# A vision-transformer encoder with hand-ordered engine lists: new step lists, the table load at the step that needs it, maxima transposed over 128 columns, image loads issued by ScalarE

## The chip, the cores and the metric

The kernel runs on one core of one Trainium2 chip, in one launch. The metric is the device time of a run in microseconds. The kernel before took 6340.61 us, the median of three runs (6319.35, 6340.61 and 6342.98).

## The reference

The input is 128 images of 3 x 224 x 224. They are cut into patches of 16 x 16; with a class token that makes 197 tokens of 128 channels an image. After that come four transformer layers, one sequence-mixing block and one block of experts:

```python
tok = patches @ conv_w + conv_b
h = concatenate([cls, tok], axis=1) + pos_embed
for i in range(4):
    y = layernorm(h, ln1_w[i], ln1_b[i])
    q, k, v = split_heads(y @ qkv_w[i] + qkv_b[i])       # 8 heads of 16
    o = softmax(q @ k.T * scale) @ v
    h = h + (merge_heads(o) @ proj_w[i] + proj_b[i])
    y = layernorm(h, ln2_w[i], ln2_b[i])
    y = gelu(y @ fc1_w[i] + fc1_b[i])                    # 256 wide
    h = h + (y @ fc2_w[i] + fc2_b[i])
h = layernorm(h, norm_w, norm_b)
# then: h = layernorm(h + gelu(long_convolution(layernorm(h) @ Win) @ Wout) + h)
#       h = layernorm(h + expert_of_argmax(h)), 8 experts of 128 -> 256 -> 128
```

## The kernel before

The change lies in the encoder, which runs from about 105 us to 5590 us of the profiled execution. After it come the mixing and the experts, which the change leaves alone; `u` and `ho`, two results of the encoder, are stored in HBM for them.

**Work units.** Two images are a pair (394 columns of tokens). Four pairs are in flight: two groups, and in each a pair 0 and a pair 1. A loop of 16 iterations (`ITERS`) takes four new pairs each time. An iteration has eight rounds. In a round one group does the first half of a layer (norm, q, k, v, row maxima of the scores) and the other group the second half (scores, exponential, weighted values, projection, feed-forward). New images enter in rounds 0 and 1, which have more to do: `emb` is the image product, `varn`, `xcz`, `varz`, `u` the final norm and the norm behind it of the pair that leaves.

**Order.** Each engine plays a list of steps written out by hand, one list for each of the rounds 0, 1 and 2 (`FIRST_ROUND`, `SECOND_ROUND`, `THIRD_ROUND`) and one for rounds 3 to 7 (`ROUND`). A step is a name, a pair and sometimes a number; `~` says that it belongs to the round before. So `~neg-1` is the transposition of the maxima of pair 1 from the last round. An engine does its list in order; it waits on semaphores where a step needs another engine's result, a free bank of PSUM or a landed DMA. `LAST` plays the parts of the lists that finish the last images after the loop.

**The steps that matter here.**
- TensorE: `b-p-n` are the matmuls for the maxima (line 836), `c-p-n` the scores (line 849), `w-p-n` the weighted values (line 868), all others dense products (lines 878 and 886). `b` and `c` share two slots of the PSUM tile `psA` in turn: a unit waits for the reader of the unit two before it. Dense products take the two banks of `psD` in turn.
- `neg` (line 938): four small matmuls transpose the maxima `nmax`, 8 columns at a time, into `psD`. `nmt` (line 1045, ScalarE) copies them to `nmT`, and `negd` (line 788, SyncE) writes them by DMA into the last row of the stacked queries `qst`. Scores of the pair wait for it.
- ScalarE: `exp` (line 989), `sq..`, `ln..` and `rs..` for the norms (lines 955, 960, 965), `lnd` and `rd` for the softmax denominators, `qhi` and `khi` (line 1025) the high halves of q and k, `oa` (line 1031), `gea` and `geb` the Gelus (line 1050). Gelu needs another activation table than the logarithms and exponentials. A table load is placed before a Gelu where the table is not the Gelu one; line 1053 loads the norm table directly after a Gelu whenever the next step that needs a table is of the norm kind.
- VectorE: `red` (line 1117) takes the maxima, `qlo` and `klo` (line 1177) the low halves, `fadd` and `padd` (line 1105) add to h, `on` (line 1189) divides.
- SyncE: `qsave`, `ksave` (line 773) write q and k to HBM; `stack` reads them back with six DMAs into `qst` and `kst` (lines 780, 784); `hod` and `ud` (lines 753, 763) store `ho` and `u`; `embd` (line 769) loads the next images once `emb` has read the old ones.
- Before the loop VectorE clears tiles (lines 1087 to 1096); all engines wait for it by `SET_UP`.

Of the kernel before, what the change touches and what calls it, by code (L numbers as in the profile page):

```python
# [73 lines left out]
def steps(text):  # L74
# [30 lines left out]
        ~fc1a-0 ~b-1-6 ~neg-0 ~b-1-7 ~fc2-0 ~w-1-3 ~b-1-1 varn-0 ~v-1 c-0-2 c-0-3 ~proj-1 ~b-1-2 xcz-0 emb-0 varz-0  # L105
        ~b-1-4 ~b-1-5 ~var2-1 c-0-0 var1-0 u-0 ~b-1-3 ~b-1-0 ~fc1a-1 ~fc1b-1 w-0-1 c-0-1 ~fc2-1 ~neg-1 c-0-7 w-0-0
# [1864 lines left out]
```

## Time and profile before

| | |
|---|---|
| median of three runs | 6340.61 us |
| the profiled execution | 6308.26 us, span 6306.4 us |
| mean granted TensorE clock | 0.956 |
| TensorE busy | 5607.0 us |
| ScalarE busy | 4771.4 us |
| VectorE busy | 4241.6 us |
| one iteration of the loop | 333.5 us, 16 of them |

A row of the waits says which engine and tile waited for which engine or DMA, for how many microseconds in total and in how many records. A row of the timeline merges neighbouring instructions of one kind; in brackets stands how long the engine had been idle before and what released it. The granted clock is a share of 2.4 GHz.

### The profile page before, as it was taken

The page shows a single profiled execution, that of the slowest core. Times are in us where ns is not written, and L with a number is a line of the kernel's source. Part 1 is how long each engine was busy: PE and PEld are TensorE (multiplying, and loading weights), DVE is VectorE, ACT ScalarE, POOL GpSimd, SP SyncE. Part 2 cuts the span into 40 slices and gives each one's busy share as a digit, 9 for nine tenths or more (in the row PEclk, how much of TensorE's full clock was granted, in tenths as well). Part 3 has the DMA queues.
Part 4 walks back from the last instruction along what each step waited for, and adds up shares of the span by engine and source line. Part 5 has one row for each costly group of instructions (what it writes and reads, how often), then busy time and mean ns, then how long its engine had stood idle before and what let it go on. Part 6 is the DMA issues. An engine that isn't in the chain of part 4 may idle for free. (4 is left out here: it accounts for less than half of the span.)

```text
span 6306.4 us, 133555 instructions
## 1 busy us (share of the span) xinstructions
PE 5607.0 (89%) x42444; PEld 3168.8 (50%) x42444; DVE 4241.6 (67%) x8477; ACT 4771.4 (76%) x8082; POOL 836.2 (13%) x929
## 2 busy tenths in 40 slices
...
GB/s 60 94 62 96 66 88 68 87 73 71 89 74 79 69 90 66 94 64 90 70 91 68 76 79 75 87 75 81 69 92 64 94 64 96 77 107 109 81 222 180
DMA packets 548812, 541.40 MB, mean 86 GB/s; under 512 B 53933, under 2 KB 518184, under 8 KB 538855
## 3 DMA queue, kind: packets, MB, share of 16 engines
...
## 5 line engine op out<-in xcount | busy, mean ns | idle before, releaser
L1117 DVE TENSOR_REDUCE nmax<-psA 69x4 f16<-69x788 f32 (+1 forms) x2058 | 1984.9, 972 | 772.8 <-PE psA L836 723.9
L989 ACT ACTIVATE prob<-psA 69x788 f32<-69x788 f32 (+1 forms) x2064 | 1651.4, 820 | 406.3 <-PE psA L849 302.4
L849 PE MATMUL psA<-qst,kst 65*128 65x197 f16 (+1 forms) x8256 | 1035.5, 255 | 218.9 <-DMA qst<-nmT 96.3
L1074 POOL TENSOR_TENSOR keo<-ksp,half_s 128x394 f16<-128x394 f16 x512 | 421.6, 846 | 4999.6 <-ACT ksp L1025 4999.6
L849 PEld LDWEIGHTS psA<-qst,kst 65*128 65x128 f16 (+1 forms) x8256 | 693.9, 107 | 738.4 <-issue 389.0
L868 PE MATMUL psO<-prob,vals 128*32 128x197 f32 (+1 forms) x16512 | 923.6, 342 | 13.0 <-ACT prob L989 1.9
L836 PE MATMUL psA<-keo,qsp 32*128 32x394 f16 (+1 forms) x4112 | 680.3, 346 | 95.9 <-issue 45.0
L836 PEld LDWEIGHTS psA<-keo,qsp 32*128 32x128 f16 (+1 forms) x4112 | 204.0, 98 | 924.5 <-issue 610.0
L868 PEld LDWEIGHTS psO<-prob,vals 128*32 128x32 f32 (+1 forms) x16512 | 438.6, 111 | 318.6 <-issue 170.5
L878 PE MATMUL psD<-sq,mean_s 128*128 128x394 f32 x1302 | 578.5, 527 | 11.0 <-ACT sq L955 10.9
L960 ACT ACTIVATE rstd<-psD,eps_s 128x394 f32<-128x394 f32 x651 | 380.2, 584 | 172.9 <-PE psD L878 171.8
L878 PE MATMUL psD<-y,fc_s 128*128 128x394 f32 x1038 | 480.5, 552 | 1.7 <-DVE usb L1163 0.2
L878 PE MATMUL psD<-y,qkv_s 128*128 128x394 f32 x1024 | 443.5, 517 | 1.6
L878 PE MATMUL psD<-gl,fc_s 128*128 128x394 f32 x1040 | 422.5, 530 | 12.4 <-ACT gl L1050 2.3
L1050 ACT ACT_TABLE_LOAD x275 | 352.8, 1283 | 66.4 <-issue 37.2
L1101 DVE TENSOR_TENSOR y<-h,rstd 128x394 f32<-128x394 f32 x583 | 337.9, 580 | 83.8 <-ACT rstd L965 83.2
L1050 ACT ACTIVATE gl<-psD,bias_s 128x394 f32<-128x394 f32 x519 | 304.5, 590 | 99.2 <-PE psD L878 92.8
L965 ACT ACTIVATE rstd<-rstd 128x394 f32<-128x394 f32 x651 | 335.1, 529 | 14.5
L1053 ACT ACT_TABLE_LOAD x260 | 333.6, 1283 | 4.7
L886 PE MATMUL psD<-qkv_s,y 128*128 128x128 f32 (+1 forms) x2056 | 308.6, 298 | 24.0 <-ACT nmT L1045 24.0
L955 ACT ACTIVATE sq<-h 128x394 f32<-128x394 f32 x583 | 304.7, 523 | 26.8 <-DVE h L1105 26.8
L878 PE MATMUL psD<-patches,conv_s 128*128 128x392 f32 x768 | 286.7, 526 | 34.7 <-DMA patches<-x 34.7
...
## 6 DMA issues: line engine op xcount, KB each, us to landing
...
kst<-qk_dram SPq DMA_DIRECT2D x1028, 98.5 KB, 3.3
...
qk_dram<-ksp SPq DMA_DIRECT2D x256, 197.0 KB, 2.4
qk_dram<-qsp SPq DMA_DIRECT2D x256, 197.0 KB, 2.9
wpk<-wp SPq DMA_DIRECT2D x106, 321.0 KB
xin<-xs_dram SPq DMA_DIRECT2D x106, 132.0 KB
...
```

The costliest lines, as they stand in the source:

```text
L836: last = pe.matmul(psA[0:tn, m, half, 0:2 * TOK], qsp[p][rows, 0, b * TOK + t0:b * TOK + t0 + tn], keo[p][rows, b, :, :], start=True, stop ...
L849: last = pe.matmul(psA[0:tn, m, j // 2, (j % 2) * TOK:(j % 2 + 1) * TOK], kst[s][p][0:ONE_ROW + 1, 4 * g + j, b * TOK + t0:b * TOK + t0 + tn],
L868: last = pe.matmul(psO[32 * j:32 * j + 32, g, b * TOK:(b + 1) * TOK], sta[0:tn, b, t, c0 + 32 * j:c0 + 32 * j + 32], prob[0:tn, (2 * n + t ...
L878: last = pe.matmul(ps[:, 0:m.shape[1]], w, m, start=(i == 0), stop=(i == len(weights) - 1))
L960: evacs(act.activation(into[p][:, :], ps[:, 0:N], ACT.Ln, bias=eps_s[:, 0:1]), at, r, step, p)
L965: act.activation(into[p][:, :], into[p][:, :], ACT.Exp, scale=-0.5).then_inc(rstd_done, 1)
L989: act.activation(prob[0:tn, n % 4, :, :].rearrange("p (a c) n -> p a c n", c=2), psA[0:tn, slot_of(at, r, ("c", p, n)), :, 0:2 * TOK].rear ...
L1050: evacs(act.activation(gl[p][:, j, :], ps[:, 0:N], ACT.Gelu, bias=bias_s[:, l2, 3 + j:4 + j]), at, r, d, p)
L1053: act.preload_act_table_set(NORM_SET)
L1074: last = pool.tensor_tensor(keo[p][:, :, e, :], ksp[p][:, 0, :].rearrange("p (b t) -> p b t", b=IMG), half_s[:, e:e + 1].unsqueeze(2).to_b ...
L1101: dve.tensor_tensor(into[p][:, :], source, inverse[p][:, :], ALU.mult).then_inc(y_done, 1)
L1117: dve.tensor_reduce(nmax[p][0:tn, b, t, 4 * g:4 * g + 4].rearrange("p (a c) -> p a c", c=2), psA[0:tn, slot_of(at, r, ("b", p, n)), :, 0:2 ...
```

## The change

- All lists are new: `FIRST_ROUND`, `SECOND_ROUND`, `THIRD_ROUND` and `ROUND`, on TensorE, ScalarE, VectorE and SyncE. The steps are the same but for `embd`. More steps of pair 0 and 1 now stand at the end of their own round instead of at the start of the next.
- ScalarE loads the norm table in front of the first norm step after a Gelu instead of behind the Gelu.
- `embd` is gone from SyncE; ScalarE issues the load of the next images behind its step `sq1` in rounds 0 and 1.
- `nmax` gets 160 columns (before: 32), and `neg` uses 128-column slices of it (each starting at the 8 columns that it needs) as weights, so that the matmuls write 128 rows of `psD`; `nmt` reads 8 of them as before.
- Six memsets fewer run before the loop.

The core of the diff; of the lists only `ROUND` and SyncE's second round are shown:

```diff
-SET_UP = 39
+SET_UP = 33
...
 SECOND_ROUND = {
...
     "SP": steps("""
-        ~hod-0 ~ksave-1 ~negd-0 ~ud-1 ~embd-0 ~qsave-1 ud-0 ~embd-1 ~stack-1 ~hod-1 ~negd-1 ksave-0 qsave-0 stack-0"""),
+        ~hod-1 ~hod-0 ~negd-0 ~ksave-1 ~ud-0 ~qsave-1 ~stack-1 ~negd-1 ksave-0 ~ud-1 qsave-0 stack-0"""),
...
 ROUND = {
     "PE": steps("""
-        ~b-1-7 ~fc1b-0 ~neg-0 ~b-1-1 ~b-1-4 ~fc2-0 ~v-1 c-0-2 c-0-3 ~proj-1 c-0-1 var1-0 ~b-1-6 c-0-0 ~var2-1 ~b-1-2
-        w-0-1 ~b-1-3 w-0-0 ~fc1a-1 ~b-1-0 ~fc1b-1 k-0 ~b-1-5 c-0-7 ~fc2-1 ~neg-1 c-0-4 c-0-5 q-0 c-0-6 w-0-2 b-0-4
-        c-1-0 w-0-3 c-1-3 v-0 c-1-2 c-1-1 var1-1 b-0-6 w-1-1 b-0-2 w-1-0 c-1-6 proj-0 c-1-7 b-0-1 q-1 c-1-4 var2-0
-        b-0-0 c-1-5 k-1 b-0-5 w-1-3 b-0-3 fc1a-0 b-0-7 w-1-2"""),
+        ~b-1-4 ~fc2-0 c-0-2 ~v-1 c-0-1 c-0-3 ~proj-1 var1-0 c-0-0 ~b-1-2 ~var2-1 ~b-1-3 w-0-0 w-0-1 ~b-1-5 ~b-1-0
+        ~fc1a-1 ~fc1b-1 ~b-1-6 k-0 ~fc2-1 c-0-7 c-0-5 ~neg-1 v-0 c-0-4 q-0 c-0-6 w-0-2 b-0-4 c-1-0 w-0-3 c-1-3
+        var1-1 c-1-2 b-0-6 b-0-2 w-1-1 c-1-1 c-1-7 proj-0 c-1-6 q-1 b-0-1 b-0-0 w-1-0 c-1-4 var2-0 b-0-5 k-1 c-1-5
+        b-0-7 fc1b-0 b-0-3 w-1-2 b-1-7 w-1-3 neg-0 fc1a-0 b-1-1"""),
     "ACT": steps("""
-        ~geb-0 ~nmt-0 ~lnd-1 ~rd-1 sq1-0 exp-0-2 exp-0-3 exp-0-1 ~sq2-1 ln1-0 exp-0-0 ~ln2-1 ~rs2-1 rs1-0 ~gea-1
-        ~geb-1 khi-0 exp-0-7 ~nmt-1 exp-0-4 exp-0-5 qhi-0 exp-0-6 sq1-1 oa-0 exp-1-0 exp-1-3 exp-1-2 exp-1-1 lnd-0
-        rd-0 ln1-1 rs1-1 exp-1-6 exp-1-7 sq2-0 qhi-1 exp-1-4 ln2-0 rs2-0 exp-1-5 khi-1 gea-0 oa-1"""),
+        ~rd-1 exp-0-2 sq1-0 exp-0-1 exp-0-3 ~sq2-1 exp-0-0 ln1-0 ~ln2-1 ~rs2-1 rs1-0 ~gea-1 ~geb-1 khi-0 exp-0-7
+        ~nmt-1 exp-0-5 exp-0-4 qhi-0 exp-0-6 oa-0 sq1-1 exp-1-0 exp-1-3 exp-1-2 lnd-0 ln1-1 rd-0 rs1-1 exp-1-1
+        exp-1-7 exp-1-6 sq2-0 qhi-1 exp-1-4 ln2-0 rs2-0 khi-1 exp-1-5 geb-0 oa-1 nmt-0 gea-0 lnd-1"""),
     "DVE": steps("""
-        ~red-0-3 ~red-0-7 ~red-1-7 ~ob-1 ~red-1-1 ~swap-1 ~fadd-0 ~red-1-4 ~on-1 ~vcp-1 ~padd-1 ~red-1-6 ~red-1-2
-        ~y2-1 ~red-1-3 y1-0 ~red-1-0 ~red-1-5 klo-0 ~fadd-1 red-0-4 qlo-0 ob-0 vcp-0 swap-0 red-0-6 on-0 red-0-2
-        y1-1 padd-0 red-0-1 qlo-1 red-0-0 y2-0 red-0-5 klo-1"""),
+        ~red-1-4 ~fadd-0 ~on-1 ~vcp-1 ~padd-1 ~red-1-2 ~red-1-3 ~y2-1 ~red-1-5 y1-0 ~red-1-0 ~red-1-6 klo-0 ~fadd-1
+        vcp-0 qlo-0 red-0-4 ob-0 swap-0 red-0-6 red-0-2 on-0 y1-1 padd-0 red-0-1 red-0-0 qlo-1 red-0-5 y2-0 klo-1
+        red-0-7 red-0-3 red-1-7 ob-1 swap-1 red-1-1"""),
...
     "SP": steps("""
-        ~negd-0 ~stack-1 ksave-0 ~negd-1 qsave-0 stack-0 ksave-1 qsave-1"""),
+        ~stack-1 ksave-0 ~negd-1 qsave-0 qsave-1 stack-0 negd-0 ksave-1"""),
 }
...
-FIRST_USED = ("qsp", "psA", "psO", "y1", "y2", "gl", "first", "keo",)
+FIRST_USED = ("qsp", "y1", "gl", "heads", "dens", "keo",)
...
-            nmax = two("nmax", [P, IMG, 2, HEADS], F16)
+            nmax = two("nmax", [P, 3 * IMG * 2 * HEADS + P // 2], F16)
...
-                        elif step == "embd":
-
-                            ready(sp, at, r, "emb", p)
-                            sp.sem_inc(ho_seen, 1)
-                            sp.dma_start(patches[p][:, :, :], x_next[bass.ds(at.it, 1), 2 * r + p].rearrange(
-                                "a p k n -> (a p) k n")).then_inc(patches_in[p], 16)
...
-                                    last = pe.matmul(ps[0:HEADS, c0:c0 + tn], nmax[p][0:tn, b, t, :], idh_s[0:tn, 0:tn],
+                                    h0 = HEADS * (2 * b + t)
+                                    last = pe.matmul(ps[:, c0:c0 + tn], nmax[p][0:tn, h0:h0 + P], idh_s[0:tn, 0:tn],
                                                      start=True, stop=True)
...
+                def table_left(steps, i):
+
+                    for r, x in (BODY["ACT"] + steps[:i])[::-1]:
+                        if x[0] in ("gea", "geb"):
                             return "gelu"
-                        if step in NORM_STEPS:
+                        if x[0] in NORM_STEPS:
                             return "norm"
...
+                        if step in NORM_STEPS and table_left(steps, i) == "gelu":
+                            act.preload_act_table_set(NORM_SET)
...
                             square(sq1, p, h[s][p][:, :])
+                            if 0 <= r < 2:
+
+                                act.dma_start(patches[p][:, :, :], x_next[bass.ds(at.it, 1), 2 * r + p].rearrange(
+                                    "a p k n -> (a p) k n")).then_inc(patches_in[p], 16)
...
-                            if next_table(steps, i) == "norm":
-                                act.preload_act_table_set(NORM_SET)
```

## Rows read from the trace of the kernel before

**Rows 1.** The page, part 1: busy time of each engine.

```profile
PE 5607.0 (89%) x42444; PEld 3168.8 (50%) x42444; DVE 4241.6 (67%) x8477; ACT 4771.4 (76%) x8082; POOL 836.2 (13%) x929
```

**Rows 2.** Waits of TensorE: waited for, us in total, times, longest.

```profile
PE psA L849 <- DMA qst<-nmT: 96.3, 112, 1.8
PE psD L938 <- DVE ksp L1177: 65.2, 112, 0.6
PE psA L849 <- DMA kst<-qk_dram: 47.8, 14, 4.3
PE psA L836 <- issue: 45.0, 12, 3.9
PE psD L878 <- DMA patches<-x: 34.7, 16, 3.3
```

**Rows 3.** Timeline of TensorE, its three long stalls in one iteration.

```profile
443.71 0.34 PE L836 MATMUL psA<-keo,qsp 32*128 32x394 f16 x2 [3.71 <-DVE nmax L1117]
...
509.23 5.70 PE L878 MATMUL psD<-patches,conv_s 128*128 128x392 f32 x12 [2.31 <-DMA patches<-x]
...
533.14 0.84 PE L849 MATMUL psA<-qst,kst 65*69 65x197 f16 x4 [3.45 <-DMA kst<-qk_dram]
```

**Rows 4.** Windows: busy PE, PEld, DVE, ACT, POOL; then PEclk, DMA share, GB/s.

```profile
506.00:509.00 3.00, 0.92 (x2) 0.00 (x0) 1.20 (x2) 1.44 (x3) 0.00 (x0) 0.50 0.28 92
509.00:512.00 3.00, 2.77 (x4) 1.51 (x5) 0.00 (x0) 0.22 (x1) 0.00 (x0) 0.50 0.01 3
...
527.00:530.00 3.00, 2.60 (x27) 1.28 (x25) 0.50 (x1) 2.83 (x5) 1.56 (x2) 1.00 1.07 191
...
533.00:536.00 3.00, 2.86 (x24) 1.68 (x25) 1.02 (x2) 0.47 (x1) 0.00 (x0) 0.50 0.16 52
536.00:539.00 3.00, 3.00 (x15) 2.72 (x14) 0.88 (x4) 1.33 (x3) 0.00 (x0) 0.50 0.09 25
```

**Rows 5.** Timeline of SyncE's DMA issues in the same iteration.

```profile
501.37 0.38 SPq L769 DMA_DIRECT2D patches<-x  x1
...
519.99 1.00 SPq L763 DMA_DIRECT2D u_dram<-usb  x2
...
526.43 1.25 SPq L784 DMA_DIRECT2D kst<-qk_dram  x2
```

**Rows 6.** Timeline of TensorE, the stalls of a later round and the next one's start.

```profile
664.99 0.53 PE L849 MATMUL psA<-qst,kst 65*69 65x197 f16 x4 [0.23 <-ACT prob L989]
...
673.24 1.12 PE L886 MATMUL psD<-qkv_s,y 128*128 128x128 f32 x8 [0.30 <-ACT nmT L1045]
675.16 0.85 PE L849 MATMUL psA<-qst,kst 65*128 65x197 f16 x8 [0.80 <-DMA qst<-nmT]
...
687.11 0.34 PE L938 MATMUL psD<-idh_s,nmax 128*8 128x128 f16 x4 [0.59 <-DVE ksp L1177]
...
711.71 0.85 PE L849 MATMUL psA<-qst,kst 65*128 65x197 f16 x8 [0.80 <-DMA qst<-nmT]
```

**Rows 7.** Timeline of ScalarE in the same round.

```profile
671.32 1.28 ACT L1053 ACT_TABLE_LOAD   x1
672.61 0.49 ACT L1045 ACTIVATE nmT<-psD 8x394 f16<-8x394 f32 x1
```

**Rows 8.** The page, part 5: the exponentials (busy us, mean ns, idle before).

```profile
L989 ACT ACTIVATE prob<-psA 69x788 f32<-69x788 f32 (+1 forms) x2064 | 1651.4, 820 | 406.3 <-PE psA L849 302.4
```

**Rows 9.** Groups by form: weight loads of 8 and of 128 columns.

```profile
L849 PEld LDWEIGHTS psA<-qst,kst 65*128 65x128 f16 x4128 | 336.4, 99 | 410.8 <-issue 251.7 <-DVE nmax L1117 95.6 <-ACT prob L989 27.9
...
L878 PEld LDWEIGHTS psD<-sq,mean_s 128*128 128x128 f32 x1302 | 202.6, 193 | 68.0 <-ACT sq L955 20.0 <-issue 19.8
...
L938 PEld LDWEIGHTS psD<-idh_s,nmax 69*8 69x8 f16 x516 | 44.8, 87 | 1.3
```

**Rows 10.** Timeline of VectorE before the loop.

```profile
95.00 2.11 DVE L1095 MEMSET psA<- 128x512 f32 x4
```

**Rows 11.** The page, part 6: DMA issues, KB each, median us to landing.

```profile
kst<-qk_dram SPq DMA_DIRECT2D x1028, 98.5 KB, 3.3
```

More of the change, by code:

```diff
@@ L88 @@
+        ~b-1-5 ~b-1-6 ~fc1a-1 ~fc1b-1 w-0-1 ~b-1-0 c-0-6 u-0 var1-0 c-0-4 c-0-5 ~neg-1 ~fc2-1 c-0-7 q-0 k-0 w-0-2
+        w-0-3 c-1-0 c-1-3 varn-1 c-1-2 v-0 c-1-1 c-1-7 w-1-1 b-0-4 xcz-1 emb-1 varz-1 b-0-6 c-1-6 proj-0 w-1-0 b-0-2
+        b-0-1 var1-1 u-1 c-1-4 c-1-5 var2-0 b-0-0 b-0-5 k-1 q-1 b-0-7 w-1-2 fc1b-0 b-0-3 b-1-7 fc1a-0 w-1-3 neg-0"""),
     "ACT": steps("""
-        ~geb-0 ~nmt-0 ~lnd-1 sqn-0 ~rd-1 exp-0-2 lnn-0 rsn-0 exp-0-1 sqz-0 exp-0-0 ~sq2-1 lnz-0 sq1-0 rsz-0 exp-0-3
-        ~ln2-1 ~rs2-1 ln1-0 rs1-0 ~geb-1 ~gea-1 khi-0 exp-0-4 ~nmt-1 exp-0-5 sqn-1 qhi-0 exp-0-6 lnn-1 exp-0-7 rsn-1
@@ L91 @@
-        exp-1-2 oa-0 exp-1-3 exp-1-0 sqz-1 lnd-0 rd-0 lnz-1 rsz-1 exp-1-1 sq1-1 exp-1-7 sq2-0 exp-1-6 ln1-1 rs1-1
-        ln2-0 rs2-0 exp-1-5 khi-1 exp-1-4 qhi-1 geb-0"""),
+        ~rd-1 sqn-0 exp-0-2 lnn-0 rsn-0 exp-0-1 exp-0-3 exp-0-0 ~sq2-1 ~ln2-1 ~rs2-1 sqz-0 lnz-0 rsz-0 sq1-0 ~gea-1
+        ~geb-1 exp-0-6 ln1-0 rs1-0 exp-0-4 ~nmt-1 exp-0-5 exp-0-7 sqn-1 khi-0 qhi-0 oa-0 exp-1-0 exp-1-3 lnn-1
+        exp-1-2 rsn-1 exp-1-1 exp-1-7 lnd-0 rd-0 sqz-1 lnz-1 rsz-1 exp-1-6 sq1-1 sq2-0 ln1-1 rs1-1 exp-1-4 exp-1-5
@@ L99 @@
     "SP": steps("""
-        ~negd-0 ~stack-1 ~negd-1 ksave-0 ud-0 qsave-0 stack-0"""),
+        ~stack-1 ~negd-1 ksave-0 qsave-0 stack-0"""),
 }
@@ L104 @@
     "PE": steps("""
[L105 to L109 removed]
+        ~fc2-0 ~b-1-1 ~b-1-4 ~v-1 varn-0 c-0-2 c-0-0 ~proj-1 c-0-3 xcz-0 c-0-1 ~var2-1 emb-0 varz-0 ~b-1-2 ~b-1-3
@@ L110 @@
+        w-0-1 ~fc1a-1 ~fc1b-1 ~b-1-6 ~b-1-0 u-0 var1-0 ~b-1-5 w-0-0 c-0-7 ~fc2-1 k-0 c-0-5 v-0 c-0-6 ~neg-1 c-0-4
+        varn-1 w-0-2 w-0-3 c-1-0 c-1-3 q-0 c-1-2 xcz-1 c-1-1 w-1-1 c-1-6 c-1-7 varz-1 w-1-0 b-0-4 b-0-2 emb-1 proj-0
+        b-0-6 c-1-4 u-1 var1-1 b-0-1 b-0-5 w-1-3 var2-0 b-0-0 q-1 k-1 c-1-5 b-0-7 fc1b-0 b-0-3 w-1-2 b-1-7 neg-0
+        fc1a-0"""),
     "ACT": steps("""
-        ~gea-0 ~nmt-0 ~oa-1 sqn-0 lnn-0 ~lnd-1 ~rd-1 rsn-0 exp-0-2 sqz-0 exp-0-3 ~sq2-1 lnz-0 rsz-0 sq1-0 ~ln2-1
@@ L112 @@
-        ~rs2-1 exp-0-0 ln1-0 ~gea-1 ~geb-1 exp-0-1 rs1-0 exp-0-7 ~nmt-1 sqn-1 khi-0 exp-0-6 exp-0-4 exp-0-5 lnn-1
-        qhi-0 rsn-1 exp-1-1 exp-1-0 exp-1-2 oa-0 exp-1-3 sqz-1 lnd-0 rd-0 exp-1-4 lnz-1 rsz-1 sq1-1 exp-1-6 sq2-0
-        exp-1-7 ln1-1 rs1-1 exp-1-5 ln2-0 qhi-1 rs2-0 khi-1 geb-0"""),
+        ~lnd-1 sqn-0 ~rd-1 lnn-0 rsn-0 exp-0-2 exp-0-0 ~sq2-1 exp-0-1 ~ln2-1 sqz-0 exp-0-3 ~rs2-1 lnz-0 rsz-0 ~gea-1
+        sq1-0 ~geb-1 ln1-0 rs1-0 exp-0-7 khi-0 exp-0-5 sqn-1 ~nmt-1 exp-0-4 exp-0-6 lnn-1 oa-0 rsn-1 exp-1-0 exp-1-3
```

60 lines of the change are left out of this document (26 added, 34 removed).

## The prediction

> **What bounds the kernel now.** I read the page's busy shares first: TensorE is busy 89% of the span, ScalarE 76%, VectorE 67% [rows 1]. So TensorE's order is the time, as long as nothing else is late. The second view is TensorE's waits. Few releasers make up its idle time: the DMA of the transposed maxima (112 waits, 0.86 us each), VectorE's low half of the keys (112, 0.58 us), the stacked keys (14, 3.4 us), the next images (16 records, 2.2 us), and "issue", the return to the top of the loop (12 records, 3.75 us) [rows 2]. The third view is the timeline of one iteration, 333.5 us of which there are 16. It has one stall of 3.71 us at the top, one of 2.31 us before the image product and one of 3.45 us before a score step [rows 3]; the reader sees that these three, once an iteration, are well over a third of the 24.4 us that its 34 stalls of 0.18 us or more add up to. The fourth is the granted clock around them: it is 0.50, which is the 1.2 GHz level, from 506 to 512 and from 533 to 539 [rows 4]. Such a stall is paid twice, once as a wait and once as matmuls at half speed.
>
> Why these two stalls exist is in SyncE's timeline [rows 5]. The load of the next images is issued at 501.37 and the product that reads it starts at 509.23 [rows 3]: it was issued 7.9 us ahead, and a load takes about that. SyncE then has `ud-0`, the store of u, next in its list, and sits on it until 519.99. Behind it stand the second image load and all six DMAs of `stack-1`, the last pair of which is issued at 526.43 and is done 5.5 us after its issue, at 533.1. So one waiting step in front of the queue makes both late.
>
> In the later rounds (three to seven, five an iteration, 80 in all) the pattern repeats every 36.55 us (675.16 to 711.71), with stalls of 0.80, 0.59, 0.30 and 0.23 us, 1.92 together [rows 6]. Two have one cause each. After the second Gelu ScalarE reloads the norm table for 1.28 us (671.32) and only then copies the maxima (672.61), although that copy needs no table; their DMA leaves after it, and the score step starts at 675.16, 2.1 us after the copy's end [rows 6, 7]. The 0.59 us is the same reload in front of `khi`, which VectorE's `klo` and then the bank of `neg` wait for.
>
> **The change part by part.** All terms are against the profiled execution, whose span is 6306.4 us and whose time is 6308.3 us; the three other runs have a median of 6340.6, 32 us more.
>
> *Image loads on ScalarE.* They leave right behind the square `sq1` of the same pair, some 35 us ahead of their reader instead of 7.9. The wait goes: 16 x 2.2 = 35 us [rows 2]. Of the half-clock stretch the busy part is lost half: 0.5 x (0.92 + 2.77) = 1.85 us, with its edges 2.2 us, x 16 = 35 us [rows 4]. Together 70 us. Bounds: 35 (another wait keeps the clock low) and 70.
>
> *SyncE's list in the second round.* `stack-1` now stands behind `~hod-1 ~hod-0 ~negd-0 ~ksave-1 ~ud-0 ~qsave-1`, all steps whose producers finished in the round before or right at its start; the waiting `ud-0` of the same round is gone from its front. The stall goes: 16 x 3.4 = 54 us [rows 2], and its half-clock stretch, 0.5 x (2.86 + 3.00) with the edge 3.3 us, x 16 = 53 us [rows 4]. Together 107 us; bounds 0 (it is late again for another reason) and 107.
>
> *Table load at the step that needs it, and ROUND.* In the new list ScalarE ends a round with `geb-0 oa-1 nmt-0 gea-0`, load, `lnd-1`. The copy of the maxima follows `neg` at once instead of behind the rest of a Gelu and a load, about 1.4 us earlier, which covers 0.80 and 0.30. `khi-0` goes ahead of the load, and `b-1-6` ahead of `k-0`, so `klo` is done while `fc2` and two score steps run on TensorE: 0.59 goes. What is late next: walking the new list with the durations of the rows (an exponential takes 0.82 us [rows 8]), score and maxima steps that reuse a PSUM slot two units later wait at four places: `b-0-2` for `exp-1-2` (0.4), `c-1-7` for `red-0-2` (0.15), `c-1-0` for `exp-0-6` (0.2), and `fc2-0` for `gea-0` (0.3); and one more score step stands directly before a maxima step, which costs about 0.2. That is 1.25 against 1.92. I take 0.6 us a round: 80 x 0.6 = 48 us. Bounds: 80 x 1.92 = 154 gained, and 80 x 0.6 = 48 lost if the new waits come on top of one that stays. The reload at the top of each iteration, hidden there behind TensorE's own 3.7 us, goes too: 0, and bounded by 16 x 1.28 = 20. ScalarE's issue of a load is 64 x 0.4 us (as on SyncE [rows 5]) = 26 us of an engine with a quarter of its time free: I take 5, bounds 0 and 26.
>
> *Maxima over 128 columns.* 1032 weight loads grow from 8 to 128 columns; the matmul's moving side is unchanged. 8 columns take 87 ns, the f16 load of 128 columns 99 ns [rows 9]: 12 ns x 1032 = 12 us if all of it were on the path, and it is fetched behind `fc2` or a score step. I take 5. The upper bound is the fp32 load of the same width, 193 ns: 106 x 1032 = 109 us. A gain is not excluded, through the clock; no row gives it a size, and I give it 0.
>
> The rule that speaks against this part is in the Trainium skill, TensorE: Matmul & The Clock Gate, section LDWEIGHTS: a load's time goes with its columns over 1.2 GHz, whatever the rows. By it the edit costs an estimated 100 ns x 1032 = 103 us. This case's rows disagree for f16, where 128 columns take 99 ns in all and 8 take 87 [rows 9], and the same page's section on Fast Weight Load says why a 128-column load that isn't fp32 may be quick. The measurement decides, and the sum stands without it.
>
> *Set-up.* The memsets of psA (2.11 us) and six of the same kind go, four small ones come; VectorE's memsets are what everyone waits for: 4 us gained [rows 10].
>
> *The loop's top.* Its 3.71 us stays, since all engines pay their return, and so do the slow matmuls behind it. The new lists put other steps there; walking them gives one wait of 0.45 us for `sqn-0` and one of 0.75 for `exp-0-1`, where the old had 0.3: 16 x 0.9 = 14 us lost.
>
> *Given back.* When a stall of 2 to 3 us goes in the first two rounds, the long norm chain there (square, mean, logarithm, exponential, product, twice over) had used it to catch up. I let a third of the 177 us come back as other waits: 59 us.
>
> Sum: -70 - 107 - 48 + 5 + 5 - 4 + 14 + 59 = -146. 6308 - 146 = 6162 for a run like the profiled one, and with the 32 us between it and the median 6194; I put the forecast at 6185 us, 2.5% faster.
>
> **Rivals.**
> 1. *Everything is kept.* Nothing is given back and the later rounds lose all four stalls: -70 - 107 - 154 - 4 = -335, 6005 us at the median; half way there is 6095. For it: TensorE is the only engine near its limit. Against: 16 exponentials, four table loads and the rest of a round's list are some 33 us of ScalarE in a round of 36, so it is the next bound [rows 7, 8].
> 2. *SyncE becomes late every round (slower).* The new ROUND puts `qsave-1` before `stack-0`; `qsave-1` needs the low half of q of the other pair, which by the walk is done 8.1 us before `c-0-2` starts. The stack's six issues end 3.8 us before it. Its last keys land 3.3 us after issue at the median [rows 11], but 5.5 in the stretch of [rows 5]. At 5.5 the score step is 1.7 us late, 128 times: 218 us, and where the clock falls as in [rows 4] half of that again, 327 - 146 = +180, 6520 us. From 4.9 us of landing on (1.1 us x 128) it eats the whole gain. For it: the margin is half a microsecond. Against: nothing else large is in flight there; the 5.5 was behind 1.2 MB of images.
> 3. *The stack stays late.* The image loads share the engines with it wherever they are issued. Then the 107 us stay and the rest of the gain is small: -70 - 48 + 20 = -98, and with 60 given back about -40, 6300 us. For it: the DMA share was 1.07 from 527 to 530, while both ran [rows 4]. Against: the loads now leave at other times.
> 4. *The wide loads cost their columns.* At 193 ns each the 109 us are on the path: -146 + 104 = -42, 6298 us. Against it the 99 ns.
> 5. *The table edit does nothing*, because the loads are placed elsewhere than written: the later rounds keep 1.92 us; -146 + 48 = -98, 6240 us.
>
> On rival 3 the Trainium skill, DMA: Bandwidth & Descriptors, section Issuing engines are not separate DMA queues, says that DMAs of all issuing engines run interleaved on the same 16 engines, and that another issuer saves only the issue time. The rows agree that the image load and the stack overlapped badly; what they show beside it is the order of SyncE's own list, a wait of 18 us that no DMA engine had a part in.
>
> **How the numbers follow.** Forecast 0.55, rival 1 0.17, rival 2 0.08, rival 3 0.08, rival 4 0.04, rival 5 0.08. The range of 8 in 10 goes from 6060, half of rival 1 and a little more, to 6305, where rivals 3 to 5 are inside and rival 2 is left out. The likeliest case alone is 6120 to 6250. Runs of this kernel differ by 0.4%, so 0.5% (6309 to 6372) is what can be told from no change. Faster: 0.85; within 0.5%: 0.07; slower: 0.08.
>
> **What would show it.** In the waits of TensorE the images' wait and that for the stacked keys should be gone or under 0.3 us each; in the windows of one iteration only one stretch at clock 0.50 should be left, behind the loop's top; the period of the later rounds should be 35.5 to 36.3 us; the copy of the maxima should start within 0.2 us of the matmul's end; the weight loads of the maxima should take about 100 ns. I am wrong if a score step of pair 0 waits for the stacked keys in every round, if the period stays at 36.5, or if new stretches at half clock appear in rounds that had none.

## The result and the profile after

| | before | after |
|---|---|---|
| median | 6341.80 us (6319.35 to 6361.40, 4 runs) | 5846.23 us (5840.23 to 5850.61, 4 runs) |
| profiled execution, span | 6306.4 us | 5844.3 us |
| mean granted clock | 0.956 | 0.974 |
| TensorE busy, and the rest of the span | 5607.0, 699.4 us | 5343.2, 501.1 us |
| one iteration, mean of fifteen | 338.1 us | 310.2 us |
| the second iteration, whose rows are shown | 339.2 us | 309.0 us |

The ratio is 0.9219 (95%: 0.9187 to 0.9251): 7.8% faster. The forecast was 6185 us, 2.5% faster, with a range of 6060 to 6305. The direction was right; the size lies far outside the range, and beyond rival 1 (6005 us) too.

One number ahead of the prediction has to be put right first: an iteration took 338.1 us before, not 333.5. That is the mean of fifteen, from the loop's first matmul (106.21) to the sixteenth top (5177.60); after, the two are at 102.53 and 4754.88. Single iterations before took 335 to 343 us; the one of [rows 3] took 339.2 (443.71 to 782.86). The loop holds nearly the whole gain: 16 x (338.1 - 310.2) = 446 us, against 462 of span.

The busy shares after, part 1 of the page, to be held against [rows 1]:

```profile
PE 5343.2 (91%) x42434; PEld 3150.1 (54%) x42434; DVE 4254.1 (73%) x8463; ACT 4678.6 (80%) x8062; POOL 835.6 (14%) x929
```

The same matmuls, fewer by only 10 records, fill 264 us less of TensorE's "busy" time. Idle time fell by 198. My sum had 88 us of busy time (the half-clock parts, 35 and 53) and took the rest of that column for fixed, while more than half of the gain lay in it.

TensorE's waits after, to be held against [rows 2] (waited for, us in total, times, longest):

```profile
PE psA L827 <- ACT prob L983: 64.2, 115, 0.6
PE psD L869 <- ACT gl L1048: 47.8, 97, 0.7
PE psD L877 <- issue: 43.4, 15, 3.3
...
PE psD L869 <- DVE y L1097: 14.4, 87, 0.8
...
PE psA L840 <- DMA kst<-qk_dram: 6.0, 14, 0.7
...
PE psA L840 <- DMA qst<-nmT: 2.3, 7, 0.6
```

The 96.3 us of the maxima's DMA are 2.3, the 47.8 of the stacked keys 6.0, and the images have no row. `klo`'s 65.2 are gone as well. In their place stand two new waits on ScalarE, for an exponential (`b-0-2`, line 827) and for the Gelu in front of `fc2`. The loop's top is as it was.

The timeline of TensorE through a later round and to the next one's start, every gap of 0.10 us or more, to be held against [rows 6]:

```profile
293.60 0.36 PE L827 MATMUL psA<-keo,qsp 32*69 32x394 f16 x2 [0.60 <-ACT prob L983]
...
302.07 0.93 PE L869 MATMUL psD<-y,fc_s 128*128 128x394 f32 x2 [0.16 <-DVE y L1097]
...
306.98 1.56 PE L869 MATMUL psD<-gl,fc_s 128*128 128x394 f32 x4 [0.49 <-ACT gl L1048]
...
327.83 0.36 PE L827 MATMUL psA<-keo,qsp 32*69 32x394 f16 x2 [0.60 <-ACT prob L983]
```

The named stalls come to 0.60 + 0.16 + 0.49 = 1.25 us a round, where the old round had 1.92. Yet the period is 34.23 us where it was 36.55 [rows 6]: 2.32 us shorter, not 0.67. The same two rounds as windows, in the columns of [rows 4]:

```profile
675.16:711.71 36.55, 33.96 (x285) 17.72 (x285) 27.48 (x48) 32.48 (x50) 3.29 (x4) 1.00 0.25 68
293.60:327.83 34.23, 32.86 (x284) 18.25 (x284) 27.76 (x47) 31.79 (x51) 3.29 (x4) 1.00 0.30 73
```

The first is before, the second after. TensorE's idle time in a round fell from 2.59 to 1.37 us. So 0.55 us more than the named stalls went in gaps too short for a row, and 1.10 us went in time that the trace calls busy in both.

ScalarE at the end of a round after, to be held against [rows 7]:

```profile
338.15 0.59 ACT L1048 ACTIVATE gl<-psD,bias_s 128x394 f32<-128x394 f32 x1
338.63 1.06 ACT L1029 ACTIVATE first_heads<-psO,half_s 128x394 f32<-128x394 f32 x2
339.75 0.49 ACT L1043 ACTIVATE nmT<-psD 8x394 f16<-8x394 f32 x1
340.49 0.59 ACT L1048 ACTIVATE gl<-psD,bias_s 128x394 f32<-128x394 f32 x1 [0.26 <-PE psD L869]
341.10 1.28 ACT L973 ACT_TABLE_LOAD   x1
342.39 0.53 ACT L1035 ACTIVATE dens<-dens 128x394 f32<-128x394 f32 x1
```

The maxima's copy (`nmT`) now stands between the Gelus and ahead of the load. Its matmul begins at 339.35 and takes 0.36, so the copy starts 0.04 us after it.

The windows of the iteration that begins at 412.42: the first 6 us after its top, then two later stretches. The columns are those of [rows 4].

```profile
412.40:418.40 6.00, 5.91 (x18) 3.42 (x18) 2.13 (x7) 1.06 (x2) 0.00 (x0) 0.52 0.55 129
418.40:430.00 11.60, 10.82 (x59) 5.71 (x60) 6.12 (x13) 7.24 (x13) 0.00 (x0) 1.00 0.02 6
430.00:446.00 16.00, 15.62 (x142) 9.70 (x142) 9.99 (x22) 15.40 (x25) 1.64 (x2) 1.00 0.30 102
```

Behind the loop's top TensorE still runs at 0.52 of 2.4 GHz, the 1.2 GHz level, and at the full clock after that. The iteration of [rows 3] had four such stretches, this one has one.

The whole trace is less tidy. Most later rounds after last 34.23 to 35 us, but 10 of the 80 last 35.9 to 36.4 us and have a stretch at the 1.2 GHz level of their own; before, none of the rounds of 36.4 to 36.5 us had one. One of the ten, the last wait ahead of the fall and the window behind it:

```profile
2225.03 0.35 PE L827 MATMUL psA<-keo,qsp 32*69 32x394 f16 x2 [0.60 <-ACT prob L983]
```

```profile
2226.40:2229.40 3.00, 3.00 (x14) 1.76 (x13) 1.61 (x4) 2.15 (x4) 0.00 (x0) 0.64 0.03 5
```

TensorE had idled for 0.60 us there, as it does at this step in the rounds that keep the clock too; in all ten the fall follows this wait. So the mean later round is 34.6 us and not 34.23; in e5, below, the mean is 35.3 and none has such a stretch.

A clock of 0.956 over 6306 us is 555 us at the 1.2 GHz level if the rest is at the full one ((1 - 0.956) / 0.5 x 6306); after, the same sum gives 304 us. At half speed half of what TensorE does in such time is lost, so the clock alone gave back an estimated 125 us at most, booked as busy.

### The profile page after: what moved, and what is told of

The parts are those of the page before. It is cut to its first block and busy times, and to the rows that moved or that the text cites. A ratio compares the mean times of both kernels' runs of the same rounds, so it can differ in the third digit from the quotient of the medians.

```text
span 5844.3 us, 133654 instructions
## 1 busy us (share of the span) xinstructions
PE 5343.2 (91%) x42434; PEld 3150.1 (54%) x42434; DVE 4254.1 (73%) x8463; ACT 4678.6 (80%) x8062; POOL 835.6 (14%) x929
## 5 line engine op out<-in xcount | busy, mean ns | idle before, releaser
L1114 DVE TENSOR_REDUCE nmax<-psA 69x4 f16<-69x788 f32 (+1 forms) x2054 | 1946.5, 970 | 286.5 <-PE psA L827 262.8
L983 ACT ACTIVATE prob<-psA 128x788 f32<-128x788 f32 (+1 forms) x2064 | 1628.7, 815 | 167.4 <-PE psA L840 133.5
L840 PE MATMUL psA<-qst,kst 65*128 65x197 f16 (+1 forms) x8256 | 1006.6, 251 | 54.6 <-ACT prob L983 18.6
L840 PEld LDWEIGHTS psA<-qst,kst 65*128 65x128 f16 (+1 forms) x8256 | 710.9, 105 | 595.0 <-issue 316.7
L859 PE MATMUL psO<-prob,vals 128*32 128x197 f32 (+1 forms) x16512 | 878.3, 335 | 3.2 <-ACT prob L983 0.6
L827 PE MATMUL psA<-keo,qsp 32*69 32x394 f16 (+1 forms) x4108 | 609.5, 345 | 64.2 <-ACT prob L983 64.2
L827 PEld LDWEIGHTS psA<-keo,qsp 32*69 32x69 f16 (+1 forms) x4108 | 183.8, 98 | 753.9 <-issue 479.9
L869 PE MATMUL psD<-y,fc_s 128*128 128x394 f32 x1036 | 442.8, 530 | 20.3 <-DVE y L1097 14.4
L869 PE MATMUL psD<-gl,fc_s 128*128 128x394 f32 x1040 | 410.5, 518 | 47.8 <-ACT gl L1048 47.8
L877 PE MATMUL psD<-qkv_s,y 128*128 128x128 f32 (+1 forms) x2056 | 288.2, 284 | 71.3 <-issue 43.4
L1182 DVE COPY vals<-psD 128x128 f32<-128x128 f32 (+1 forms) x1028 | 225.3, 280 | 164.0 <-PE psD L877 161.5
L973 ACT ACT_TABLE_LOAD x259 | 332.3, 1283 | 4.6
L1048 ACT ACT_TABLE_LOAD x259 | 332.3, 1283 | 4.5
L1048 ACT ACTIVATE gl<-psD,bias_s 128x394 f32<-128x394 f32 x518 | 302.7, 588 | 34.6 <-PE psD L869 24.7
```

The costliest lines, as they stand in the source:

```text
L827: last = pe.matmul(psA[0:tn, m, half, 0:2 * TOK], qsp[p][rows, 0, b * TOK + t0:b * TOK + t0 + tn], keo[p][rows, b, :, :], start=True, stop ...
L840: last = pe.matmul(psA[0:tn, m, j // 2, (j % 2) * TOK:(j % 2 + 1) * TOK], kst[s][p][0:ONE_ROW + 1, 4 * g + j, b * TOK + t0:b * TOK + t0 + tn],
L859: last = pe.matmul(psO[32 * j:32 * j + 32, g, b * TOK:(b + 1) * TOK], sta[0:tn, b, t, c0 + 32 * j:c0 + 32 * j + 32], prob[0:tn, (2 * n + t ...
L869: last = pe.matmul(ps[:, 0:m.shape[1]], w, m, start=(i == 0), stop=(i == len(weights) - 1))
L973: act.preload_act_table_set(NORM_SET)
L983: act.activation(prob[0:tn, n % 4, :, :].rearrange("p (a c) n -> p a c n", c=2), psA[0:tn, slot_of(at, r, ("c", p, n)), :, 0:2 * TOK].rear ...
```

## The experiments

Each kernel ran beside the kernel before on the same chip (medians of that: 6349.54 us for e1 to e4, 6313.08 for e5 to e8, 6311.74 for e9 to e11). These differ by 0.6%, so a difference between two groups comes out differently by ratios and by medians (e5 to after: 165 or 138 us); between groups I go by the iteration, the mean of fifteen from the loop's first matmul to its sixteenth top.

| run | time, us | ratio (95%) | iteration, us | TensorE busy, us |
|---|---|---|---|---|
| before | | 1 | 338.1 | 5607.0 |
| e1 late table | 6170.48 | 0.9742 (0.9693 to 0.9790) | 328.0 | 5571.4 |
| e2 stack first | 6241.07 | 0.9836 (0.9790 to 0.9883) | 334.0 | 5570.2 |
| e3 images on ScalarE | 6096.49 | 0.9612 (0.9569 to 0.9655) | 324.4 | 5502.2 |
| e8 two of four image loads early, on SyncE | 6149.07 | 0.9734 (0.9704 to 0.9763) | 328.4 | 5547.0 |
| e5 = e1 and e3 | 5984.51 | 0.9480 (0.9457 to 0.9504) | 317.8 | 5501.4 |
| e6 = e5, stack first, wide maxima | 5982.30 | 0.9482 (0.9459 to 0.9505) | 317.5 | 5475.6 |
| e7 after, table load as before | 5888.43 | 0.9334 (0.9311 to 0.9358) | 312.8 | 5368.3 |
| e4 after, maxima as before | 5851.15 | 0.9227 (0.9186 to 0.9268) | 309.8 | 5358.6 |
| after | 5846.23 | 0.9219 (0.9187 to 0.9251) | 310.2 | 5343.2 |
| e11 after, v ahead of fc2 | 5917.92 | 0.9378 (0.9353 to 0.9404) | 314.6 | 5385.0 |
| e9 = e5, half exp and max | 5768.90 | 0.9135 (0.9106 to 0.9163) | 304.0 | 5393.5 |
| e10 after, half exp and max | 5682.06 | 0.8997 (0.8969 to 0.9025) | 299.6 | 5242.4 |

**e1, the late table load alone, in the old lists.**

```diff
+                        if step in NORM_STEPS and table_left(steps, i) == "gelu":
+                            act.preload_act_table_set(NORM_SET)
...
-                            if next_table(steps, i) == "norm":
-                                act.preload_act_table_set(NORM_SET)
```

> The kernel before with one edit: the norm table is loaded in front of the step that needs it, all lists as they were. Theory A (the reload in front of nmt and khi caused the stalls of 0.80, 0.30 and 0.59 us in every round): the three go or halve, 1.0 to 1.7 us in each of 128 rounds, 130 to 215 us faster. Theory B (the stalls are a property of the lists; the load only moves to another place of a full ScalarE): under 40 us of change, and the later rounds keep 36.5 us.

It took 2.6%, some 165 us. The maxima's DMA falls from 96.3 us in 112 waits [rows 2] to 18.9 in 27, and `klo`'s wait is gone. The timeline of TensorE over one later round, gaps of 0.20 us or more:

```profile
690.30 0.53 PE L849 MATMUL psA<-qst,kst 65*69 65x197 f16 x4 [0.55 <-DVE nmax L1116]
...
715.70 0.53 PE L849 MATMUL psA<-qst,kst 65*69 65x197 f16 x4 [0.22 <-ACT prob L990]
725.51 0.53 PE L849 MATMUL psA<-qst,kst 65*69 65x197 f16 x4 [0.55 <-DVE nmax L1116]
```

0.80, 0.59 and 0.30 are all gone; the next thing that is late, VectorE's maxima, costs 0.55. The period is 35.2 us. So this edit is worth 1.3 us a later round, 5 x 1.3 = 6.5 of the iteration's 10.1 us. The rest lies in the rounds 0 to 2, where the same reload stood and where I had counted nothing.

**e2, the stack ahead of u's store, alone.**

```diff
-        ~hod-0 ~ksave-1 ~negd-0 ~ud-1 ~embd-0 ~qsave-1 ud-0 ~embd-1 ~stack-1 ~hod-1 ~negd-1 ksave-0 qsave-0 stack-0"""),
+        ~hod-0 ~ksave-1 ~negd-0 ~ud-1 ~embd-0 ~qsave-1 ~stack-1 ud-0 ~embd-1 ~hod-1 ~negd-1 ksave-0 qsave-0 stack-0"""),
```

> The kernel before with one step moved in SyncE's list of the second round: the stack of pair 1 stands ahead of the store of u for pair 0 and the second image load. Theory A (the list's order alone made the keys late): the stall of 3.4 us and its stretch at half clock go, 85 to 110 us faster. Theory B (part of it comes back as other waits in the same iteration): 40 to 70 us. Theory C (the images on the same DMA engines kept them late): under 20 us.

1.6%, some 104 us, as the term of 107 had it. The keys' stall is gone; the images' wait (43.5 us in 16) stays. By the iteration it is less, 4.1 us or 66 us in all; the iterations of this kernel lie between 328 and 340 us, so one of them says little.

**e3, the images issued by ScalarE, alone.**

```diff
-        ~hod-0 ~ksave-1 ~negd-0 ~ud-1 ~embd-0 ~qsave-1 ud-0 ~embd-1 ~stack-1 ~hod-1 ~negd-1 ksave-0 qsave-0 stack-0"""),
+        ~hod-0 ~ksave-1 ~negd-0 ~ud-1 ~qsave-1 ud-0 ~stack-1 ~hod-1 ~negd-1 ksave-0 qsave-0 stack-0"""),
...
                             square(sq1, p, h[s][p][:, :])
+                            if 0 <= r < 2:
+
+                                act.dma_start(patches[p][:, :, :], x_next[bass.ds(at.it, 1), 2 * r + p].rearrange(
```

> The kernel before with the image loads taken off SyncE's list and issued by ScalarE behind the square; lists otherwise as they were, so the stack of pair 1 still stands behind the store of u. Theory A: the wait for the images and its slow stretch go, 50 to 75 us, and the keys land some 2 us earlier since no image load is ahead of them, 30 to 60 us more. Theory B (given back): 30 to 50 us in all.

It took 3.9%, some 245 us: more than the image and the stack terms together (177) and than its own theory A allowed (135 at most), and this without touching the stack. SyncE's timeline in this kernel shows why the stack was cured too, although `ud-0` still stands before it:

```profile
490.19 0.39 SPq L766 DMA_DIRECT2D qk_dram<-qsp  x1
504.34 1.26 SPq L762 DMA_DIRECT2D u_dram<-usb  x2
...
508.29 1.73 SPq L777 DMA_DIRECT2D kst<-qk_dram  x2
```

SyncE still sits for 14 us on u's store. Counted from the iteration's top (433.19 here, 443.71 before), u's store leaves at 71.2 us where it was 76.3, as TensorE no longer loses 2.3 us and half its clock to the images ahead of u. The last keys leave at 75.1 us where it was 82.7 [rows 5]: the second image load no longer stands between. So the keys' stall had followed from the images' one. Either cure is enough, and the two terms were no sum. The load's issue on ScalarE, and the product that reads these images:

```profile
450.14 0.34 ACTq L1002 DMA_DIRECT2D patches<-x  x1
...
495.15 4.11 PE L871 MATMUL psD<-patches,conv_s 128*128 128x392 f32 x12
```

The load follows `sq1-0` of round 0 and fills the buffer of pair 0, which `emb-0` of round 1 reads: 45.0 us of lead where it was 7.9. There is no gap in brackets, and 4.11 us for 12 matmuls that took 5.70 behind the stall [rows 3]. The later rounds are unchanged at 36.45 us. TensorE's busy time falls by 105 us and its idle time by 108.

**e8, two image loads early, but still on SyncE.**

```diff
-        ~negd-0 ~stack-1 ~negd-1 ksave-0 ud-0 qsave-0 stack-0"""),
+        ~negd-0 ~stack-1 ~negd-1 ksave-0 ud-0 qsave-0 stack-0 embd-0"""),
...
-        ~hod-0 ~ksave-1 ~negd-0 ~ud-1 ~embd-0 ~qsave-1 ud-0 ~embd-1 ~stack-1 ~hod-1 ~negd-1 ksave-0 qsave-0 stack-0"""),
+        ~hod-0 ~embd-1 ~ksave-1 ~negd-0 ~ud-1 ~qsave-1 ud-0 ~stack-1 ~hod-1 ~negd-1 ksave-0 qsave-0 stack-0"""),
```

> The kernel before with both image loads of the first round kept on SyncE but issued some 20 us earlier, the first at the end of the first round's list, the second right behind the first store of ho. Theory A (the time of issue counted, not the issuing engine): 0.955 to 0.97 of the time before, near the 0.961 with the loads on ScalarE. Theory B (only a queue of its own cures it, since the loads stand in front of the stack on SyncE's): the images' wait goes, the keys' stall stays, 0.98 to 0.99.

2.7%, a little short of theory A. The edit moves the two loads that had been late: they leave at 469.35 and 471.48, for products at 494.62 and 517.74. Both stalls are gone, so the time of issue was the larger part of e3's gain. Of the rest (3.9 against 2.7%) the trace shows a new stall, once an iteration. TensorE's timeline, and SyncE's before it:

```profile
557.62 0.50 PE L849 MATMUL psA<-qst,kst 65*128 65x197 f16 x4 [1.32 <-DMA qst<-nmT]
```

```profile
540.37 0.36 SPq L769 DMA_DIRECT2D patches<-x  x1
...
542.75 0.53 SPq L773 DMA_DIRECT2D qk_dram<-qsp  x1
549.82 0.65 SPq L780 DMA_DIRECT2D qst<-qk_dram  x1
...
552.44 1.26 SPq L784 DMA_DIRECT2D kst<-qk_dram  x2
553.81 0.52 SPq L773 DMA_DIRECT2D qk_dram<-ksp  x1
554.44 0.72 SPq L788 DMA_DIRECT2D qst<-nmT  x1
```

The other two loads of the iteration stay in the third round's list, at 540.37 and 555.50, where ScalarE in e3 had issued them at 500.82 and 525.38. The stack starts only 7.1 us after the write of q behind the first of them (542.75 to 549.82); in e3, with no load there, it is 3.2 us (542.61 to 545.79). The maxima's DMA then stands behind the stack's six issues (549.82 to 553.7), and behind its stall the clock is 0.72 for 6 us. The issue itself costs as much on either engine (0.34 us on ScalarE, 0.38 on SyncE [rows 5]); the load's median landing is 5.3 us in e3 and 6.8 in e8 (7.0 before).

The Trainium skill, DMA: Bandwidth & Descriptors, section Issuing engines are not separate DMA queues, says that another issuer saves issue time alone. These runs don't decide that. The 1.2% between e3 and e8 holds the other engine and the earlier issue of the other two loads together, and no run has all four early on SyncE. What e3 shows is only that loads issued elsewhere no longer stand behind u's store in SyncE's list, as the second one did for 18 us [rows 5].

**e5 and e6, the edits together in the old lists.** e5 is e1 and e3 in one kernel; e6 adds e2's line and the wide maxima.

> The kernel before with two edits, the late table load and the image loads on ScalarE, compute lists as they were. Alone they gave 2.6% and 3.9%. Theory A (they cure different stalls and add up): 0.974 x 0.961 = 0.936, some 5940 us, which leaves about 90 us for all new compute lists together. Theory B (the second uses the slack that the first made): 0.95 or above.

> The kernel before with the late table load, the images on ScalarE, the stack ahead of the store of u, and the wide maxima. Theory A (the stack's stall is cured already by the image loads): the same as with two edits within 0.5%. Theory B (the stack still waits in places): 20 to 50 us faster than with two. What is left to the changed kernel is then the work of the compute lists.

e5 came to 0.948, nearer its theory B than A. The product of its parts is 0.974 x 0.961 = 0.936, so some 1.2% is lost between them; on iterations 10.1 + 13.7 = 23.8 us against 20.3. The traces show where most of these 3.5 us lie. The round that begins some 115 us after the top (559.12 before) took 39.66 us on average before, as 13 of 15 iterations had their fourth stretch at half clock in it. It takes 36.52 in e1, 36.13 in e3 and 35.42 in e5. Either edit alone takes that stretch away nearly always (2 of 15 and none are left), so its price is counted twice, some 2.4 us an iteration. e6 is e5 (5982.30 and 5984.51 us): the stack's place and the wide maxima add nothing once the images are early. What is left to the new lists and the boundaries between rounds is then 138 us by medians, 165 by ratios, or 317.8 - 310.2 = 7.6 us an iteration.

**e4 and e7, single edits taken back from the kernel after.**

```diff
-                                    last = pe.matmul(ps[:, c0:c0 + tn], nmax[p][0:tn, h0:h0 + P], idh_s[0:tn, 0:tn],
+                                    last = pe.matmul(ps[0:HEADS, c0:c0 + tn], nmax[p][0:tn, h0:h0 + HEADS], idh_s[0:tn, 0:tn],
```

> The changed kernel with the maxima transposed 8 columns at a time again, all else as changed. By the prediction's step the wide form costs 5 us, so this one is 0 to 12 us faster. Rival (the wide form keeps the clock up or loads faster): this one is 10 to 60 us slower, with more stretches at half clock in its later rounds.

No difference (0.9227 and 0.9219, the intervals overlap almost wholly). The loads of the maxima by form, in the kernel after and in e4:

```profile
L930 PEld LDWEIGHTS psD<-idh_s,nmax 128*128 128x128 f16 x514 | 47.1, 98 | 40.5 <-issue 39.8
```

```profile
L930 PEld LDWEIGHTS psD<-idh_s,nmax 128*8 128x8 f16 x514 | 40.6, 85 | 28.5 <-issue 7.4
```

Sixteen times the columns for 13 ns, and none of it seen in the time.

e7 puts the norm table's load back behind the Gelu, in the new lists:

```diff
-                        if step in NORM_STEPS and table_left(steps, i) == "gelu":
-                            act.preload_act_table_set(NORM_SET)
...
+                            if next_table(steps, i) == "norm":
+                                act.preload_act_table_set(NORM_SET)
```

> The changed kernel with the norm table loaded directly behind the Gelu again. Theory A (khi, and oa with nmt, gain from going ahead of the load): khi comes 1.3 us later in every round and fc2 and neg of the other pair behind it; 0.3 to 1 us a round, 40 to 130 us slower. Theory B (the new lists hide it): under 20 us.

e7 is slower than the kernel after by 2.6 us an iteration (42 us by medians, 73 by ratios), where the same edit had been worth 10.1 in the old lists. So new lists and late load overlap: most of what the load delayed, the lists had moved ahead of it. The lists without it already stand at 312.8.

**e9 and e10: how much of "busy" is hidden waiting?** If ScalarE and VectorE were never late, a round would last as long as TensorE's own work in that order. Both kernels have half of the columns of the exponentials and maxima: e9 the old lists with e5's edits, e10 the new.

```diff
-                            act.activation(prob[0:tn, n % 4, :, :].rearrange("p (a c) n -> p a c n", c=2),
+                            act.activation(prob[0:tn, n % 4, :, :].rearrange("p (a c) n -> p a c n", c=2)[:, :, :, 0:98],
```

> The kernel with two edits and the old compute lists, in which each exponential and each maximum works on only 98 of 197 columns of a head (that part of the softmax is left out), so that ScalarE and VectorE are some 0.35 us faster in each; TensorE's work is the same. Its later rounds took 35.2 us, the changed kernel's 34.3. Theory A (the old lists lose about 1 us a round in waits below what the profile names): both relaxed kernels come to the same round within 0.3 us, near 33. Theory B (TensorE packs the new order better by itself): this one stays 0.8 us or more a round above the relaxed changed kernel.

> The changed kernel with the same shortened exponentials and maxima (the same part of the softmax left out). Theory A: its rounds shrink from 34.3 to about 33, the 1.25 us of named waits, and equal those of the old lists. Theory B: the same 33, with the old lists at 33.8 or above.

TensorE's timeline of e9 in a later round, from one maxima transposition to its next occurrence, with no gap of 0.10 us or more between the two:

```profile
630.52 0.35 PE L931 MATMUL psD<-idh_s,nmax 128*8 128x128 f16 x4
...
663.84 0.34 PE L931 MATMUL psD<-idh_s,nmax 128*8 128x128 f16 x4
```

The same view of e10, with all its gaps of 0.10 us or more:

```profile
570.21 1.56 PE L869 MATMUL psD<-gl,fc_s 128*128 128x394 f32 x4 [0.49 <-ACT gl L1048]
...
590.38 0.36 PE L827 MATMUL psA<-keo,qsp 32*69 32x394 f16 x2 [0.30 <-ACT prob L983]
...
603.37 1.56 PE L869 MATMUL psD<-gl,fc_s 128*128 128x394 f32 x4 [0.49 <-ACT gl L1048]
```

e9's round takes 33.32 us and e10's 33.16, 0.16 apart. That is theory A of both expectations: with ScalarE and VectorE relieved the two orders take nearly the same time, where at full size they are 0.99 apart (35.22 and 34.23). So, by the periods, most of what the new `ROUND` gains it gains because these engines make TensorE wait less. Now the same rounds split by the window view into TensorE's busy and idle time:

| lists | full size: period, busy, idle | relieved: period, busy, idle | busy less |
|---|---|---|---|
| old (e5, e9) | 35.22, 33.89, 1.33 | 33.32, 33.05, 0.27 | 0.84 |
| new (after, e10) | 34.23, 32.86, 1.37 | 33.16, 32.12, 1.04 | 0.74 |
| old less new | 0.99, 1.03, -0.04 | 0.16, 0.93, -0.77 | 0.10 |

In either order 0.7 to 0.8 us a round of "busy" goes when the other engines are relieved: waiting that the column hides. The new order's busy time is also some 0.9 us lower in both states, but relieved it has 0.77 us more idle time. Whether that order would reach a round of 32.4 us without e10's two named waits (0.49 and 0.30), or whether its busy time is lower because a wait in front of a step shortens the step behind it, no run shows. All this rests on one round of each kernel. By whole iterations the lists' gain is 7.6 us at full size and 4.4 relieved (304.0 - 299.6); of the 4.4 the later rounds have one.

**e11, one step further: v before fc2.** To take away the 0.49 us before `fc2`, `v-1` was put ahead of it, and its copy ahead of `fadd-0` on VectorE.

```diff
-        ~b-1-4 ~fc2-0 c-0-2 ~v-1 c-0-1 c-0-3 ~proj-1 var1-0 c-0-0 ~b-1-2 ~var2-1 ~b-1-3 w-0-0 w-0-1 ~b-1-5 ~b-1-0
+        ~b-1-4 ~v-1 ~fc2-0 c-0-2 c-0-1 c-0-3 ~proj-1 var1-0 c-0-0 ~b-1-2 ~var2-1 ~b-1-3 w-0-0 w-0-1 ~b-1-5 ~b-1-0
```

> The changed kernel with v of pair 1 ahead of the second feed-forward product of pair 0 in rounds 2 to 7, and its copy first on VectorE. It fills the 0.49 us in which TensorE waits for the Gelu in each of these rounds. If that wait is worth its length: 96 x 0.4 = 40 us faster. If the next product takes it over, because the copy now stands ahead of fadd and on: unchanged or up to 30 us slower.

It is slower than the kernel after: 72 us by medians, 4.4 us an iteration, beyond both expectations (40 us faster, or at most 30 slower). Its timeline in a later round, gaps of 0.10 us or more:

```profile
297.64 0.35 PE L827 MATMUL psA<-keo,qsp 32*69 32x394 f16 x2 [0.60 <-ACT prob L983]
...
314.36 0.50 PE L840 MATMUL psA<-qst,kst 65*69 65x197 f16 x4 [0.47 <-ACT prob L983]
315.23 0.92 PE L869 MATMUL psD<-on,projp_s 128*128 128x394 f32 x2 [0.37 <-DVE on L1186]
332.66 0.36 PE L827 MATMUL psA<-keo,qsp 32*69 32x394 f16 x2 [0.60 <-ACT prob L983]
```

The Gelu's wait is gone, and 0.47 for an exponential and 0.37 for `on` have come. My reading, which no run tested further: `v` between two score steps had covered the exponential (0.82 us [rows 8], longer than a score step), and it now stands ahead of all of them. The named wait was taken away, and what the moved step had covered was not.

## Why the prediction was wrong, and where right

**The bound, and the cause of each stall: right in the main.** TensorE's order is the time as long as nothing else is late, and e9 and e10 (13.8 and 10.6 us an iteration faster than e5 and the kernel after) show how much else is late. The images' load issued too late, u's store in front of the stack, the reload in front of the maxima's copy: e3 (and e8), e2 and e1 show each one. That a stall of 2 to 4 us is paid twice, once as a wait and once as matmuls at the 1.2 GHz level, held too; e3 gains as much busy time (105 us) as idle time (108).

**Images and stack, 70 + 107: too small, and not a sum.** By ratios e3 alone brought 246 us and e2 alone 104 (213 and 67 by span). They share a stall: e6 shows that the second cure adds nothing. That e3 exceeds the 177 has one part that the trace names: the fourth stretch at half clock of an iteration (581 to 587 before) is gone as well. I had priced only two. The lead of the loads is 45 us (42 in the kernel after, 429.66 to 471.79), more than the 35 that I wrote; they take 5.3 us, so it makes no difference.

**"Given back", 59: wrong.** I let a third of the gain come back in the rounds 0 and 1. e3 gave nothing back. No row spoke for that third. The 3.5 us an iteration that e1 and e3 lose against their sum are near it in size (56 us), but they are a stretch counted twice, and not new waits.

**The table load and the new lists, 48: the step that failed.** The prediction put it as 80 rounds x 0.6 us, bounded by 80 x 1.92 = 154. By spans, one edit upon another: before to e3 213 us, e3 to e5 (the late load) 102, e5 to after (the lists, with two edits that e6 shows to be worth nothing) 148. So this term is 250 us, where 48 stood; that is 202 of the 316 us that the sum was short. Four things are in that:

- *The named waits.* The walk of the new list was right to a few hundredths: it said `b-0-2` for an exponential 0.4 (0.60 measured), `fc2` for a Gelu 0.3 (0.49), and 1.25 us of new waits in all (1.25). The difference of 0.67 a round is real. It is just not the gain.
- *The number of rounds.* The maxima's DMA had 112 waits [rows 2], which is 7 an iteration, not 5. I read the count and multiplied by 80. e1 shows 10.1 us an iteration where five rounds of it give 6.5.
- *The rounds 0 to 2.* They had no share in the term. Of the lists' 7.6 us an iteration the later rounds give 5 x 0.7 (means of 35.3 and 34.6 us), and the other 4 come from there.
- *Busy time as a fixed sum.* The period fell by 2.32 us and the named waits by 0.67. Of the 1.65 between, 0.55 is idle time in gaps too short for a row and 1.10 is booked as busy; e9 and e10 show that 0.7 to 0.8 us of a round's busy time is hidden waiting in either order, and leave open what the rest is. I had set this at zero and called 1.92 an upper bound, which it is not. The Trainium skill, Perfetto Trace Analysis, section Identifying the Most-Contended Engine, warns that matmul busy time doesn't tell how near TensorE is to its limit. This case agrees, with 264 us of busy time gone at the same work; an estimated 125 of them at most are the clock's.

**Wide maxima, +5: right in effect** (e4: nothing). The weight load took 98 ns, as the f16 row of 128 columns had said (99 [rows 9]). The rule of the Trainium skill, TensorE: Matmul & The Clock Gate, section LDWEIGHTS, gave an estimated 103 us more. The measurement decides against that: the rule's estimate for 128 columns (107 ns) is near the 98 measured, but 8 columns took 85 to 87 ns and not the estimated 7, so little was left to grow. **The loop's top, +14: too high.** The two waits of 0.45 and 0.75 that the walk gave are 0.15 and 0.58, and the gap at the top itself is 3.16 us in the iteration above and was 3.71; no run shows the top alone. **Set-up, -4: right.** The loop's first matmul starts at 102.53 instead of 106.21. **ScalarE's issues, +5:** 0.34 us each, 64 times, with no wait in TensorE's list that names them.

**The rivals.** 1 (all is kept, 6005) came nearest and was still 159 us short, since it too counted named waits alone. 2 (SyncE late in every round): the keys' wait is 6.0 us in 14 records, once an iteration; their landing stayed at 3.5 us. 3 and 4 are refuted by e3 and e4. 5 held in neither order of lists (e1, e7).

**The signs that I had named.** The copy right behind its matmul, loads of 100 ns, images' wait gone: as written. One stretch at half clock left: so in the iteration shown, but 10 of the 80 later rounds have a new one, which I had named as a sign of being wrong. These rounds last 1.6 to 2.2 us longer, so it costs some 18 us. Keys under 0.3 us: 0.43 on average. The period of 35.5 to 36.3 us: no, 34.23 (34.6 on average), and this is the one sign on which the size hung.

What stays open: which of the moved steps in rounds 0 to 2 bring the lists' 4 us there, why the clock falls in some later rounds of the new order, and why the same matmuls have less busy time in it.
